# Two transformer blocks on eight cores: dummy matmuls, pad clearing and a DMA wait rearranged at the head, dummy matmuls taken out at the end of the first attention

## The chip, the cores and the metric

One Trainium2 chip, all 8 cores. Each core runs the whole program on its own eighth of `x`, without talking to the others. The metric is the device time of the slowest core in microseconds (us). The work of a core is written by hand for five engines: PE (TensorE, with its weight loads shown as PEld), DVE (VectorE), ACT (ScalarE), POOL (GpSimd) and SP (SyncE, which here only issues DMAs). Engines meet through semaphores: `wait_ge(s, n)` holds an engine's own queue until semaphore `s` has reached `n`.

## The reference

Each core has `x` of 256 tokens by 256 features and a condition vector of 256. Two blocks follow each other, and each does

    mod = silu(c) @ wmod            # six vectors of 256: shift, scale, gate, twice
    h = layernorm(x) * (1 + scale_a) + shift_a
    x = x + gate_a * attention(h)
    h = layernorm(x) * (1 + scale_b) + shift_b
    x = x + gate_b * ffn(h)

Block 0 has plain softmax attention with 16 heads of 16 and a rotary embedding, then a mixture of 16 experts (176 wide, the best 6 of a softmax). Block 1 has differential attention and a gated FFN of 1024. The change touches only the start of block 0 (modulation, layer norm, QKV projection) and the last instructions of its attention.

## The kernel before

**Order.** Nothing is planned by a program: `program()` has one function per engine, and each engine carries out its list in the order in which it is written.

**SP's list at the head** (L1589 to L1601, then `weights_load`, L751): the condition vector; the columns of wmod for the shift, 256 KB (L1590, semaphore `columns_in`) and for the scale, 256 KB (L1591, `scale_in`); the Q and K half of the projection weights, 512 KB (L1593, `w_in`), the V part, 256 KB (L1594, `wv_in`); the rest of wmod, 1 MB (L1595); `wo` (L1596); the rest of the constants (L1597); four small tables; then the FFN weight tiles of 384 KB, of which the first four have free slots. ACT's list begins with two DMAs of its own, `x` (256 KB, L1668, `x_in`) and the first constants with the identity matrix (80 KB, L1669, `consts_in`).

**PE's list at the head** (L1624 to L1638): 14 dummy matmuls of 512 columns on a tile of zeros (`keep_clock`, L107: `keep_clock(pe, c, bank, count)` does `count` of them, into a PSUM bank that nobody reads), the shift half of the modulation (`modulation_tensor`, L153, 8 matmuls), 2 dummies, the scale half (8 more), the four transposes of the normalised `x` (`norm_tensor`, L265), 2 dummies, the QKV projection (`qkv_tensor_project`, L308, 16 matmuls; the first 8 need `w_in`, the rest `wv_in`), the turning of Q and K (`qkv_tensor_turn`, L434), and attention 0.

**DVE's list at the head**: the zeros for the dummies (L1773), EPS, two memsets of half of `k_pad` each (64 partitions by 2048 elements, L1777), the layer norm's statistics (L236, L240), the normalised `x` in two halves (`ln_xn`, L245), shift and scale out of PSUM (L163, L164), and half of `h` (L279). `k_pad` holds the keys of the even heads in the upper 64 partitions of one half and of the odd heads in the lower 64 partitions of the other; the other 64 partitions of each half must be zero. They are written once, and PE asks for them (`pads_set`) only ahead of attention 0.

**ACT's list at the head**: its two DMAs, the Silu of the condition vector (L1671), the loading of the table with Ln and Exp (L1672), the reciprocal deviation as Ln and Exp (L254, L257), the other half of `h` (L272), then copies of the QKV products.

**POOL's list at the head**: it clears the stacks (L1731 to L1742), makes two casts that need the rest of the constants (L1745, L1746), splits FFN weight tiles into a high and a low part (L761, L767) and scales `wo` by the gate (L495), which has to wait for the gate.

**The end of attention 0** (`attention0_tensor`, L541 on). `keys(h)` makes the scores of head h (L583), ACT takes their exponentials (L670, `exp_done`), `values(g)` multiplies the four heads of group g with V (L595, 16 matmuls, some in pairs of 8 further up) and also yields the sums of the exponentials. DVE copies the sums (L707), ACT inverts them as Ln and Exp (L674, L679), DVE scales the output of the group (L714, `scaled`), and `project(g)` multiplies it with `wo` (L608, 4 matmuls) and adds to the block's output in PSUM. After the last head PE does: `project(0)`, a wait for `exp_done` of head 12, 3 dummies, `values(3)`, `project(1)`, `project(2)`, 2 dummies, `project(3)`. Then DVE adds the result to `x` (L474) and the second layer norm follows.

Of the kernel before, what the change touches and what calls it, by code (L numbers as in the profile page):

```python
# [21 lines left out]
F32 = mybir.dt.float32  # L22
# [4 lines left out]
ACT = mybir.ActivationFunctionType  # L27
# [3 lines left out]
P = 128  # L31
T, D = 256, 256
BT = T // P
KD = D // P
HW = 16
STACK = 4 * HW
HEADS = 16
# [66 lines left out]
def keep_clock(pe, c, bank, count):  # L104

    for _ in range(count):
        pe.matmul(c.ps[:, bank, :], c.warm[:, 0:P], c.warm[:, :], start=True, stop=True)  # L107
# [411 lines left out]
def key0_bank(h):  # L519
    return 1 - h % 2 if h < LATE0 else (4, 5, 0, 1)[(h - LATE0) % 4]  # L520
# [20 lines left out]
def attention0_tensor(pe, c, q, o, mo, next_mo):  # L541
    ps = c.ps

    def rows(h):


        wait_from_one(pe, o.max_done, h - 2)
        for qt in range(BT):
            mm = pe.matmul(ps[:, row0_bank(h), qt * T:(qt + 1) * T], c.q_rows[:, h // 2, qt * P:(qt + 1) * P],  # L549
                           c.k_pad[h % 2][:, h // 2, :], start=(qt == 0), stop=(qt == BT - 1), skip_group_check=True)  # L550
        mm.then_inc(o.scores_done, 1)

    def turn_maxima(g):

        pe.wait_ge(o.max_done, PER_GROUP * (g + 1))

        wait_from_one(pe, o.max_placed, 2 * g)
        for qt in range(BT):
            mm = pe.transpose(ps[0:HEADS, 6, qt * P:(qt + 1) * P], c.maxima[g][:, qt, :], c.ident)
        for qt in range(BT if g in SHARED else 0):  # L560
            mm = pe.matmul(ps[64:64 + HEADS, 6, qt * P:(qt + 1) * P], c.maxima[g][:, qt, :], c.ident,
                           start=(qt == 0), stop=(qt == BT - 1), skip_group_check=True)
        mm.then_inc(o.max_turned, 1)

    def keys(h):

        if h % PER_GROUP == 0:
            pe.wait_ge(o.max_placed, 2 * (h // PER_GROUP + 1))

        if h < LATE0:  # L570
            wait_from_one(pe, o.exp_done, h - 1)
            if h == 0:

                pe.wait_ge(o.max_done, 6)
            if h == 1:

                pe.wait_ge(next_mo.sems.mod_ready, 2 * (next_mo.i + 1))
        elif h < LATE0 + 2:
            pe.wait_ge(o.max_done, HEADS)
        else:  # L580
            pe.wait_ge(o.exp_done, h - 3)
        for kt in range(BT):
            mm = pe.matmul(ps[:, key0_bank(h), kt * T:(kt + 1) * T], c.k_pad[h % 2][:, h // 2, kt * P:(kt + 1) * P],  # L583
                           c.q_rows[:, h // 2, :], start=(kt == 0), stop=(kt == BT - 1), skip_group_check=True)
        mm.then_inc(o.keyed_done, 1)

    def values(g, tiles=range(BT)):

        pe.wait_ge(o.exp_done, PER_GROUP * (g + 1))

        wait_from_one(pe, o.scaled, g - 1)
        for kt in tiles:
            for j in range(PER_GROUP):
                h = PER_GROUP * g + j
                mm = pe.matmul(ps[VT * j:VT * (j + 1), 2 + g % 2, 0:T], q.v[:, kt, h, :],  # L595
                               c.probs[:, h % 8, kt * T:(kt + 1) * T], start=(kt == 0), stop=(kt == BT - 1),
                               skip_group_check=True)
        if BT - 1 in tiles:
            mm.then_inc(o.o_done, 1)

    def project(g):
        pe.wait_ge(o.scaled, g + 1)
        pe.wait_ge(o.wo_gated, g + 1)
        if g == 0:

            pe.wait_ge(o.max_placed, 2 * GROUPS)
        for t in range(BT):
            mm = pe.matmul(ps[:, y0_bank(t), 0:D], c.o[:, g, t * P:(t + 1) * P], c.wo[:, g, :],  # L608
                           start=(g == 0), stop=(g == GROUPS - 1), skip_group_check=True)
            if g == GROUPS - 1:  # L610
                mm.then_inc(o.y_done, 1)

    wait_rows(pe, q, 4)

    pe.wait_ge(q.v_copied, BT)
    for h in range(ROWS_AHEAD0):
        rows(h)
        if h < 2:
            qkv_tensor_turn(pe, c, q, 6 + h, 7 + h)
        elif h < 2 + 2 * KD:  # L620
            modulation_tensor(pe, c, next_mo, h - 2, h - 1)
        else:
            keep_clock(pe, c, 7, 1)
        if h == PER_GROUP:

            wait_rows(pe, q, len(q.plan))
            turn_maxima(0)
    for h in range(HEADS):
        if h < LATE0:
            keys(h)  # L630
        if h in TURN_AT:
            turn_maxima(1 + TURN_AT.index(h))
        if h == LATE0 - 1:
            keys(h + 1)
        if LATE0 <= h + 1 and h + 2 < HEADS:
            keys(h + 2)
        if h + ROWS_AHEAD0 < HEADS:
            rows(h + ROWS_AHEAD0)
        if h in VALUES_AT:
            g, kt = divmod(VALUES_AT.index(h), BT)  # L640
            values(g, (kt,))
        if h in (2, 3):
            gate_tensor(pe, c, mo, h - 2, h - 1)
        if h == PROJECT_AT:
            project(0)

            pe.wait_ge(o.exp_done, HEADS - 3)
    keep_clock(pe, c, key0_bank(HEADS - 4), 3)
    values(GROUPS - 1)
    for g in range(1, GROUPS - 1):  # L650
        project(g)
    keep_clock(pe, c, key0_bank(HEADS - 4), 2)
    project(GROUPS - 1)


# [805 lines left out]
def program(nc, args):  # L1461
    with ExitStack() as stack:
# [125 lines left out]
        def _(sp):  # L1588
            sp.dma_start(c.cond[:], args.cond).then_inc(cond_in, 16)  # L1589
            sp.dma_start(c.wmod[:, :, 0:D], args.wmod[0][:, :, 0:D]).then_inc(mo0a.columns_in, 16)  # L1590
            sp.dma_start(c.wmod[:, :, D:2 * D], args.wmod[0][:, :, D:2 * D]).then_inc(mo0a.scale_in, 16)  # L1591
            w_qkv0 = args.w_attn[0][:, 0:KD * QKV].rearrange("p (k n) -> p k n", k=KD)
            sp.dma_start(c.w_qkv[:, :, 0:512], w_qkv0[:, :, 0:512]).then_inc(q0.w_in, 16)  # L1593
            sp.dma_start(c.w_qkv[:, :, 512:QKV], w_qkv0[:, :, 512:QKV]).then_inc(q0.wv_in, 16)  # L1594
# [28 lines left out]
        @block.tensor  # L1623
        def _(pe):  # L1624
            pe.wait_ge(warm_set, 1)
            keep_clock(pe, c, 7, 14)
            pe.wait_ge(cond_silu_done, 1)
            modulation_tensor(pe, c, mo0a, 0, KD)
            keep_clock(pe, c, 7, 2)
            modulation_tensor(pe, c, mo0a, KD, 2 * KD)  # L1630
            pe.wait_ge(consts_in, 16)
            norm_tensor(pe, c, norm0a)
            keep_clock(pe, c, 7, 2)
            qkv_tensor_project(pe, c, q0)
            qkv_tensor_turn(pe, c, q0, 0, 6)
            pe.wait_ge(pads_set, 2)
            pe.wait_ge(fills, FILLS)
            attention0_tensor(pe, c, q0, o0, mo0a, mo0b)  # L1638

            keep_clock(pe, c, 2, 4)  # L1640
            pe.wait_ge(o0.x_added, BT)
            gate_tensor(pe, c, mo0b)
            norm_tensor(pe, c, norm0b)
            keep_clock(pe, c, 2, 4)
            router_tensor(pe, c, r, norm0b)
            pe.wait_ge(c.which_done, 1)
            mlp_tensor(pe, c, moe, lambda: router_tensor_turn(pe, c, r))

            keep_clock(pe, c, 2, 1)
            gate_tensor(pe, c, mo1a)  # L1650
            modulation_tensor(pe, c, mo1a)
            keep_clock(pe, c, 2, 2)
            norm_tensor(pe, c, norm1a)
            keep_clock(pe, c, 2, 4)
            qkv_tensor_project(pe, c, q1)
            qkv_tensor_turn(pe, c, q1, 0, len(q1.plan))
            pe.wait_ge(bf_done, 2)
            attention1_tensor(pe, c, q1, o1, mo1b)

            keep_clock(pe, c, 2, 4)  # L1660
            norm_tensor(pe, c, norm1b)
            gate_tensor(pe, c, mo1b)
            keep_clock(pe, c, 2, 2)
            mlp_tensor(pe, c, ffn, None)

        @block.scalar
        def _(a):
            a.dma_start(c.x[:], args.x).then_inc(x_in, 16)  # L1668
            a.dma_start(c.consts[:, 0:C_FIRST], args.consts[:, 0:C_FIRST]).then_inc(consts_in, 16)  # L1669
            a.wait_ge(cond_in, 16)  # L1670
            a.activation(flat(c.cond_silu), flat(c.cond), ACT.Silu).then_inc(cond_silu_done, 1)  # L1671
            a.preload_act_table_set("natural_log_exp_and_others")  # L1672
            a.wait_ge(eps_set, 1)
            norm_scalar_rstd(a, c, norm0a)
            norm_scalar(a, c, norm0a)
            for t in range(BT):
                qkv_scalar_plain(a, c, q0, t)
# [94 lines left out]
        def _(v):  # L1772
            v.memset(c.warm[:], 0.0).then_inc(warm_set, 1)  # L1773
            v.memset(c.eps[:], EPS).then_inc(eps_set, 1)
            for half in range(2):
                other = slice(64 * (1 - half), 64 * (1 - half) + 64)
                v.memset(c.k_pad[half][other, :, :].bitcast(F32), 0.0).then_inc(pads_set, 1)  # L1777
            norm_vector(v, c, norm0a, lambda t: v.wait_ge(x_in, 16))
            modulation_vector(v, c, mo0a)
            norm_vector_h(v, c, norm0a)  # L1780
# [154 lines left out]
```

## Time and profile before

| what | us |
|---|---|
| median of 3 runs | 191.03 (190.74 to 191.07) |
| the profiled execution | 191.0 |
| span of its slowest core (core 3), first to last instruction | 188.9 |
| the profiled execution's time outside that span | 2.1 |
| spans of the eight cores | 187.7 to 188.9 |

All rows and times in this document are those of the profiled execution, from the start of the core's span, and of core 3 unless another core is named. A row of the timeline has start, length, engine, line, operation, output and inputs, shapes, how many were merged into the row, and in brackets how long the engine was idle before it and what released it. The chain of waits follows the program back from its last instruction: at each step to what released that instruction, or to the one before it on its engine.

### The profile page before, as it was taken

Reading aid. Unit: us, or ns where it says so; the run is one execution under the profiler, and the core shown is the slowest. Engines: PE = TensorE matmul, PEld = TensorE weight load, DVE = VectorE, ACT = ScalarE, POOL = GpSimd, SP = SyncE. Lnnn points to the kernel's source line nnn. Section 1 sums busy time; section 2 is a strip of 40 time slices with the busy share of each in tenths; the row PEclk is TensorE's granted clock in tenths of the full one; section 3 lists DMA queues with packets and bytes.
Section 4 is the critical chain, followed back from the end, with each engine's and each line's share of the span. In section 5 each row is a group of like instructions: output and inputs, shape, how many; then the busy total and the mean of one; then the engine's idle time right before and its main releaser. Section 6 shows DMA issues by size and latency. Waiting matters only on the chain.

```text
span 188.9 us, 3917 instructions; the slowest of 8 cores (187.7 to 188.9 us)
## 1 busy us (share of the span) xinstructions
PE 174.3 (92%) x1386; PEld 138.3 (73%) x1386; DVE 120.7 (64%) x308; ACT 106.3 (56%) x232; POOL 93.5 (49%) x97
## 2 busy tenths in 40 slices
PE   7798999899799999999999997798999888999992
PEld 2355896456499999999998786565665555789982
DVE  5528896743767666555555899798664566655543
ACT  4327968692358666666666318915666873254340
POOL 8821992079408888888884045492366740000000
PEclk9999999999999999999999999999999999999999
DMA  4799642002502699889998000000000000000001
GB/s 112 206 304 309 208 142 71 3 2 83 149 18 68 156 253 257 249 234 265 266 272 251 25 0 0 3 2 2 1 5 1 4 2 0 3 0 0 3 0 56
DMA packets 9458, 18.82 MB, mean 100 GB/s; under 512 B 1440, under 2 KB 4288, under 8 KB 9440
## 3 DMA queue, kind: packets, MB, share of 16 engines
q1 hardware_dynamic: 9152, 18.24, 34.3%
q10 hardware_dynamic: 288, 0.34, 0.5%
q8 instruction: 11, 0.18, 0.4%
q14 instruction: 7, 0.06, 0.1%
HBM read 18.28 MB, written 0.26 MB: 98 GB/s over the span
## 4 chain that ended last, share of the span: by engine, by line
PE 71%; DVE 9%; ACT 7%; DMA 5%; issue 4%; SPq 1%; POOL 1%; DVEq 0%; ACTq 0%; POOLq 0%
PE ps L827 21%; PE ps L868 10%; PE ps L1178 5%; DMA wmod<-in_wmod 4%; PE ps L107 3%; PE ps L153 3%; PE ps L595 2%; PE ps L1167 2%; PE ps L308 2%; PE ps L583 2%; PE ps L549 2%; PE ps L608 2%; PE ps L1128 2%; PE ps L1211 2%; PE ps L434 2%
## 5 line engine op out<-in xcount | busy, mean ns | idle before, releaser
L767 POOL TENSOR_TENSOR w_lo<-w_raw,w_hi 128x768 fp32r<-128x768 f32 x30 | 55.3, 1849 | 25.6 <-ACT w_hi L759 17.3
L827 PE MATMUL ps<-q_rows,w_hi 128*128 128x256 f32 x240 | 44.5, 284 | 0.0
L827 PEld LDWEIGHTS ps<-q_rows,w_hi 128*128 128x128 f32 x240 | 37.4, 192 | 0.4 <-issue 0.4
L827 PE MATMUL ps<-q_rows,w_lo 128*128 128x256 f32 x120 | 33.7, 283 | 0.0
L868 PE MATMUL ps<-w_hi,q_rows 128*128 128x256 f32 x120 | 26.2, 285 | 0.5 <-DVE q_rows L912 0.5
L759 ACT ACTIVATE w_hi<-w_raw 128x768 fp32r<-128x768 f32 x24 | 20.0, 844 | 9.3 <-PE ps L868 9.3
L827 PEld LDWEIGHTS ps<-q_rows,w_lo 128*128 128x128 f32 x120 | 23.0, 192 | 0.0
L868 PEld LDWEIGHTS ps<-w_hi,q_rows 128*128 128x128 f32 x120 | 20.7, 191 | 0.9 <-DVE q_rows L912 0.9
L904 DVE TENSOR_TENSOR ps<-probs,ps 128x256 f32<-128x256 f32 x22 | 9.4, 429 | 17.9 <-PE ps L857 17.8
L107 PE MATMUL ps<-warm 128*128 128x512 bf16 x58 | 18.6, 420 | 1.3 <-DVE warm L1773 1.3
L1438 POOL TENSOR_SCALAR_AFFINE_SELECT probs<-probs 128x256 f32<-128x256 f32 (+1 forms) x24 | 11.7, 490 | 13.5 <-ACT probs L1281 13.4
L880 ACT ACTIVATE probs<-ps 128x256 f32<-128x256 f32 x30 | 11.5, 384 | 11.7 <-PE ps L827 11.7
L899 DVE TENSOR_TENSOR probs<-probs,ps 128x256 f32<-128x256 f32 x30 | 12.6, 420 | 7.9 <-ACT probs L880 6.3
L1281 ACT ACTIVATE probs<-ps 128x512 f32<-128x512 f32 x24 | 13.7, 584 | 6.1 <-PE ps L1167 5.4
L868 PE MATMUL ps<-w_lo,q_rows 128*128 128x256 f32 x60 | 17.0, 283 | 0.0
L700 DVE TENSOR_REDUCE maxima<-ps 128x2 f32<-128x512 f32 x16 | 10.5, 689 | 2.3 <-PE ps L549 2.2
L1333 DVE TENSOR_REDUCE unit_maxima<-ps 128x2 f32<-128x512 f32 x16 | 10.4, 685 | 2.0 <-PE ps L1130 1.6
L868 PEld LDWEIGHTS ps<-w_lo,q_rows 128*128 128x128 f32 x60 | 11.5, 192 | 0.0
L308 PE MATMUL ps<-w_attn,h 128*128 128x256 f32 (+2 forms) x48 | 10.9, 383 | 0.3 <-ACT h L272 0.3
L670 ACT ACTIVATE probs<-ps 128x512 f32<-128x512 f32 x16 | 9.0, 593 | 3.3 <-PE ps L583 3.2
L107 PEld LDWEIGHTS ps<-warm 128*128 128x128 bf16 x58 | 6.1, 109 | 6.1 <-issue 2.5
L308 PEld LDWEIGHTS ps<-w_attn,h 128*128 128x128 f32 x48 | 7.9, 190 | 3.6 <-issue 1.9
(179 smaller groups left out, 353.1 us busy)
## 6 DMA issues: line engine op xcount, KB each, us to landing
w_raw<-in_w_tiles SPq DMA_DIRECT2D x30, 384.0 KB, 5.0
wmod<-in_wmod SPq DMA_DIRECT2D x8, 256.0 KB, 5.7
w_attn<-in_w_attn SPq DMA_DIRECT2D x4, 320.0 KB, 6.0
w_attn<-in_w_attn SPq DMA_DIRECT2D x2, 512.0 KB, 10.1
wmod<-in_wmod SPq DMA_DIRECT2D x1, 1024.0 KB, 11.0
x_tokens<-in_x ACTq DMA_DIRECT2D x1, 256.0 KB, 3.4
w_attn<-in_w_attn SPq DMA_DIRECT2D x1, 256.0 KB, 8.4
q_rows<-max_rows SPq DMA_DIRECT2D x16, 2.0 KB
```

Source lines behind the costliest of these rows:

```text
L107: pe.matmul(c.ps[:, bank, :], c.warm[:, 0:P], c.warm[:, :], start=True, stop=True)
L308: mm = pe.matmul(c.ps[:, bank, at:at + hi - lo], c.h[:, k, t * P:(t + 1) * P], c.w_qkv[:, k, lo:hi], start=(k == 0), stop=(k == KD - 1))
L700: v.tensor_reduce(c.maxima[h // PER_GROUP][:, :, h:h + 1], ps[:, row0_bank(h), :].rearrange("p (q k) -> p q k", q=BT), AX.X, ALU.max).then ...
L759: eng.activation(w.hi[t % W_SLOTS][:], w.raw[:, t % RAW_SLOTS, :], ACT.Copy).then_inc(w.hi_done, 1)
L767: g.tensor_tensor(w.lo[t % W_SLOTS][:], w.raw[:, t % RAW_SLOTS, :], w.hi[t % W_SLOTS][:].bitcast(F32), ALU.subtract)\
L827: mm = pe.matmul(c.ps[:, up_bank(n), part * T:(part + 1) * T], a[:, at:at + P], b[:, k, :], start=(first and e == 0), stop=(last and e == ...
L868: mm = pe.matmul(c.ps[:, y_bank(t), 0:D], a[:, n % 2, t * P:(t + 1) * P], b[:, 2 * KD * P:], start=(n == m.first and e == 0), stop=(n == m ...
L880: a.activation(c.silu[:, n % 2, :], c.ps[:, up_bank(n), 0:T], ACT.Silu).then_inc(m.sems.silu_done, 1)
L899: v.tensor_tensor(c.act[:, n % 2, :], c.silu[:, n % 2, :], c.ps[:, up_bank(n), T:2 * T], ALU.mult)\
L1281: a.activation(c.probs[:, m % PROB_SLOTS, :], ps[:, key_bank(m), :], ACT.Exp, scale=SCALE).then_inc(o.exp_done, 1)
L1333: v.tensor_reduce(o.maxima[p][:, 1, i:4:2], by_half(bank), AX.X, ALU.max).then_inc(o.max_done, 1)
L1438: g_.affine_select(out=at, in_=at, compare_op=ALU.is_ge, fill=0.0, base=0, pattern=[[0, count], [1, P]], channel_multiplier=-1).then_inc(o ...
```

## The change

At the head, SP waits for `x` before it issues the projection weights and everything behind them; PE does the transposes of the normalised `x` ahead of the scale half of the modulation, and the four dummies there stand at other places; of the two clearings of `k_pad`, one stays on DVE and the other goes to ACT in four pieces (64 partitions by 2 x 256, each a copy of the zeros), one before the Silu and three after the reciprocal deviation; PE therefore waits for `pads_set` of 5 in place of 2. At the end of attention 0, the wait for `exp_done` of head 12 and both groups of dummies (3 and 2) are gone.

```diff
@@ attention0_tensor
         if h == PROJECT_AT:
             project(0)
-
-            pe.wait_ge(o.exp_done, HEADS - 3)
-    keep_clock(pe, c, key0_bank(HEADS - 4), 3)
     values(GROUPS - 1)
     for g in range(1, GROUPS - 1):
         project(g)
-    keep_clock(pe, c, key0_bank(HEADS - 4), 2)
     project(GROUPS - 1)
@@ sync
             sp.dma_start(c.wmod[:, :, D:2 * D], args.wmod[0][:, :, D:2 * D]).then_inc(mo0a.scale_in, 16)
+            sp.wait_ge(x_in, 16)
             w_qkv0 = args.w_attn[0][:, 0:KD * QKV].rearrange("p (k n) -> p k n", k=KD)
             sp.dma_start(c.w_qkv[:, :, 0:512], w_qkv0[:, :, 0:512]).then_inc(q0.w_in, 16)
@@ tensor
             modulation_tensor(pe, c, mo0a, 0, KD)
-            keep_clock(pe, c, 7, 2)
-            modulation_tensor(pe, c, mo0a, KD, 2 * KD)
             pe.wait_ge(consts_in, 16)
             norm_tensor(pe, c, norm0a)
             keep_clock(pe, c, 7, 2)
+            modulation_tensor(pe, c, mo0a, KD, 2 * KD)
+            keep_clock(pe, c, 7, 2)
             qkv_tensor_project(pe, c, q0)
             qkv_tensor_turn(pe, c, q0, 0, 6)
-            pe.wait_ge(pads_set, 2)
+            pe.wait_ge(pads_set, 5)
@@ scalar
             a.dma_start(c.consts[:, 0:C_FIRST], args.consts[:, 0:C_FIRST]).then_inc(consts_in, 16)
+
+            def clear_pad(piece):
+                a.activation(c.k_pad[1][0:64, 2 * piece:2 * piece + 2, :], c.warm[0:64, :].rearrange("p (j n) -> p j n", j=2),
+                             ACT.Copy).then_inc(pads_set, 1)
+
+            a.wait_ge(warm_set, 1)
+            clear_pad(0)
             a.wait_ge(cond_in, 16)
             a.activation(flat(c.cond_silu), flat(c.cond), ACT.Silu).then_inc(cond_silu_done, 1)
             a.preload_act_table_set("natural_log_exp_and_others")
             a.wait_ge(eps_set, 1)
             norm_scalar_rstd(a, c, norm0a)
+            for piece in range(1, 4):
+                clear_pad(piece)
             norm_scalar(a, c, norm0a)
@@ vector
             v.memset(c.eps[:], EPS).then_inc(eps_set, 1)
-            for half in range(2):
-                other = slice(64 * (1 - half), 64 * (1 - half) + 64)
-                v.memset(c.k_pad[half][other, :, :].bitcast(F32), 0.0).then_inc(pads_set, 1)
+            v.memset(c.k_pad[0][64:P, :, :].bitcast(F32), 0.0).then_inc(pads_set, 1)
             norm_vector(v, c, norm0a, lambda t: v.wait_ge(x_in, 16))
```

## Rows read from the trace of the kernel before

**Rows 1.** The cores: span and mean granted TensorE clock.
```profile
core 1: 187.9 us, clock 0.996
core 3: 188.9 us, clock 1.000
```

**Rows 2.** Chain of waits, head: start us, length us, what.
```profile
1.99 7.16 DMA wmod<-in_wmod
9.29 1.08 PE ps L153 x8
...
10.91 0.57 ACT h L272
...
11.57 1.53 PE ps L308 x3
```

**Rows 3.** Timeline of core 1, PE: scale half of the modulation, first projection matmuls.
```profile
8.25 1.08 PE L153 MATMUL ps<-cond_silu,wmod 128*128 128x64 f32 x8
...
10.53 1.95 PE L308 MATMUL ps<-w_attn,h 128*128 128x512 f32 x4 [0.33 <-DVE h L279]
```

**Rows 4.** Timeline of the head, DVE and ACT.
```profile
3.95 1.76 DVE L1777 MEMSET k_pad<- 64x2048 f32 x1 [0.48 <-issue]
...
4.27 1.28 ACT L1672 ACT_TABLE_LOAD   x1
...
6.50 0.48 ACT L254 ACTIVATE ln_log_var<-ln_moments,eps 128x1 f32<-128x1 f32 x2 [0.95 <-DVE ln_moments L240]
...
7.11 0.73 DVE L245 TENSOR_SCALAR ln_xn<-x_tokens,ln_moments,ln_rstd 128x256 f32<-128x256 f32 x2 [0.46 <-ACT ln_rstd L257]
...
10.48 0.15 DVE L164 TENSOR_SCALAR scale0a<-ps 128x2 f32<-128x2 f32 x1
```

**Rows 5.** Timeline of the head, PE: first dummies, shift half, next two dummies.
```profile
1.26 5.14 PE L107 MATMUL ps<-warm 128*128 128x512 bf16 x14 [1.26 <-DVE warm L1773]
...
7.17 1.08 PE L153 MATMUL ps<-cond_silu,wmod 128*128 128x64 f32 x8 [0.78 <-DMA wmod<-in_wmod]
...
8.08 0.59 PE L107 MATMUL ps<-warm 128*128 128x512 bf16 x2
```

**Rows 6.** Timeline, ACT: an ACT copy as large as one piece of the pad.
```profile
19.03 0.59 ACT L445 ACTIVATE k_pad<-ps 64x512 fp32r<-64x512 f32 x1
```

**Rows 7.** DMA: issue of the projection weights, their landing, x's landing, one stretch's rate.
```profile
2.62 0.59 SPq L1593 DMA_DIRECT2D w_attn<-in_w_attn  x1
...
DMA to landing us min/median/max: 8.0/8.0/8.0
...
x_tokens<-in_x ACTq DMA_DIRECT2D x1, 256.0 KB, 3.4
...
4.00:5.00 1.00, 1.00 (x3) 0.30 (x2) 1.00 (x1) 0.93 (x2) 1.00 (x1) 1.00 0.40 56
```

**Rows 8.** Timeline, POOL: the scaling of wo.
```profile
38.76 2.81 POOL L495 TENSOR_TENSOR w_attn<-w_attn,gate0a 128x256 f32<-128x256 f32 x4 [9.32 <-DVE gate0a L206]
```

**Rows 9.** Chain of waits, end of attention 0.
```profile
41.08 1.06 PE ps L608 x4
42.14 0.65 PE ps L107 x3
42.79 1.00 PE ps L595 x16
43.79 1.93 PE ps L608 x8
45.71 0.43 PE ps L107 x2
46.14 0.45 PE ps L608 x2
```

**Rows 10.** Timeline, end of attention 0: the last exponentials, the last scaling.
```profile
40.86 1.08 ACT L670 ACTIVATE probs<-ps 128x512 f32<-128x512 f32 x2
...
45.23 0.42 DVE L714 TENSOR_TENSOR o<-ps,roped 128x256 f32<-128x256 f32 x1 [0.93 <-ACT roped L679]
```

## The prediction

> **What bounds the kernel now.** I read the spans of the cores first, then the chain of waits at the two places that the diff touches, then the timeline of each engine there, then the DMAs. The spans [rows 1] say which core sets the time: core 3 with 188.9, a full us above core 1. The chain and the timeline say why. On core 3 the first matmul of the QKV projection starts at 11.57 [rows 2], on core 1 at 10.53 [rows 3]: 1.04 apart, as the spans are. From there to the end both cores take the same 177.3 (188.9 - 11.57 and 187.9 - 10.53, up to rounding). So whatever makes the slowest core's projection start earlier or later comes out one for one at the end, and I can price the head by this one start.
>
> At the head the chain is a single DMA: the scale columns of wmod, issued at 1.99, land 7.16 later; PE takes them at 9.29, and h and the projection follow [rows 2]. The statistics of x are not on it: they wait for DVE's second pad clearing until 5.71, and the normalised x is done at 7.11 + 0.73 = 7.84 [rows 4], over 2 us before PE transposes it. At the end of attention 0 the chain runs through PE alone, and two of its pieces are dummies, 0.65 at 42.14 and 0.43 at 45.71 [rows 9].
>
> **The end of attention 0.** Removed: five dummies and a wait. Values of group 3 need the last exponentials, which end at 40.86 + 1.08 = 41.94 [rows 10], and a PE that has left project(0), at 42.14 [rows 9]. So the three dummies cover no wait, and values(3) moves ahead by their 0.65. The copy of the sums, the inversion and the last scaling hang on it and move along: the scaling ends at 45.23 + 0.42 = 45.65 now [rows 10], then at 45.00. Project(1) and (2) end at 45.71 - 0.65 = 45.06 [rows 9], so project(3) finds its operand just ready, and the other two dummies' 0.43 goes as well: 1.08 in all. The margin of 0.06 is less than a handover: from the end of h (10.91 + 0.57 = 11.48) to the first matmul on it (11.57) go 0.09 [rows 2]. I take 1.0; the ends are 0.65 (the second pair only becomes a wait for the scaling) and 1.1. The removed wait for head 12's exponential held the dummies alone, since values(3) waits for head 15's.
>
> **The order at the head.** In place of scale half, transposes, h it is transposes, scale half, h. With the scale half at 9.29 as now, DVE has the scale out at 10.48 + 0.15 = 10.63 [rows 4]; h then starts some 0.08 later in place of 10.91: 0.2 gained. The transposes need the normalised x at 7.84 or earlier and PE is free of the shift half at 8.08 [rows 5], so they (at most 0.54, what lies between 9.29 + 1.08 = 10.37 and h at 10.91 [rows 2]) and the two dummies (0.59 [rows 5]) lie in the stretch in which PE waits for the landing anyway, and end by 9.21, before 9.29. Only if the scale columns land sooner does this order become the limit: with the shift half straight behind the warm-up (1.26 + 5.14 = 6.40) [rows 5] and the normalised x at 7.8, the transposes go from 7.9 to 8.4, the two dummies 0.43 more [rows 9], and the scale half can start at about 8.8, 0.5 before 9.29, so 0.7 in all.
>
> **The pads.** DVE loses one memset of 1.76 [rows 4]; the statistics then start when x lands, at 0.80 + 3.4 = 4.2 [rows 7], not 5.71. ACT gets four copies of 0.59 [rows 6]. The first stands ahead of the Silu, behind a semaphore of DVE's first memset (set before PE's dummies start at 1.26), and ACT has room there. Whether Copy as ACT's first function brings a table load of its own no row shows: nothing, or one more of 1.28 as at 4.27 [rows 4]. I take one, since that load too stands at a change of function: Ln then starts near 6.4 in place of 6.50, so the earlier statistics bring nothing, and nothing is lost. Without it Ln starts about 5.6 and the normalised x is ready near 6.9, which is on the chain only if the columns too land by 8.4, for another 0.4. The last three copies follow the deviation (about 7.1 now) and end near 8.9, with h not due before 10.6: hidden, and with 1.7 to spare. PE asks for five pads only ahead of attention 0, when the keys are already being copied into the pad, at 19.03 [rows 6].
>
> **The wait on SP.** It holds back nine transfers and the FFN tiles behind them; the two wmod transfers on the chain go out before it, and ACT's queue is not touched. The Q and K weights go out at about 4.3 in place of 2.62 [rows 7], and all behind them up to 1.7 later. Who waits for these: PE for Q and K, which landed at 2.62 + 8.0 = 10.6, 0.95 before use. V's weights are needed only after eight matmuls. Constants and FFN tiles feed POOL, which has 9.32 of idle time before it scales wo [rows 8]: hidden, and without that cover a delay of 1.7 would reach project(0). What the wait does to landings no row shows. From 4 to 5 us the DMA engines are busy for 0.40 of the time and move 56 GB/s (the row's last two numbers) [rows 7], with both wmod transfers pending: they do not wait for bandwidth then, so fewer transfers in flight may free them or not. Bounds for the scale columns: no change (0.2 gained at the head) to soon enough that PE's order decides (0.7). Bounds for Q and K: no later than now, since they queue behind wmod anyway, to 1.7 later. I take 0.35 for the head, nearer to no change, as the one row that I have is of a transfer that crawled without filling the engines.
>
> **Sum.** 1.0 + 0.35 = 1.35 less: the profiled 191.0 (188.9 and 2.1 around it) becomes 189.65. The median of the runs is 191.03, 0.03 above, so 189.7. With the ends of the terms, 0.65 + 0.2 and 1.1 + 0.7, this case runs from 189.2 to 190.2; with no second table load and columns by 8.4 it would reach 188.8, which needs both at once.
>
> **The rivals.**
> *The weights come late.* If landing follows issue with the same 8.0, Q and K land at 12.3, the projection starts at 12.35 in place of 11.57, 0.8 later, and of the 1.0 at the end 0.2 is left: 190.8. It decides from a landing past 11.3 on. For it: 8.0 was the time from issue with the queue in this state [rows 7]. Against it: these weights stood behind wmod, whose second part landed only at 9.15 [rows 2], so most of their 8.0 was a queue that the later issue would find shorter. The Trainium skill speaks for this rival: "DMA: Bandwidth & Descriptors", section "Rules for kernel authors", wants a DMA issued early and waited for late, so that its fixed setup is covered. By that rule the time would be the 190.8.
> *PE's clock falls (slower).* The dummies are PE's work just before the second layer norm, where PE waits for DVE and ACT. If the clock drops to 1.2 GHz there and has to be earned back, one such climb costs what the warm-up shows: 14 dummies in 5.14 [rows 5], where two take 0.43 at 2.4 GHz [rows 9], so 3.0 for 14: 2.1 lost. Then 189.7 + 2.1 = 191.8. It decides from one fall on. Against it: the four dummies that stand behind project(3) stay, the work around the removed ones closes up without leaving a gap over 0.1, and core 3's mean clock is 1.000 [rows 1]. For it speaks the Trainium skill, "TensorE: Matmul & The Clock Gate", Part 1: the slow clock is the default, and activity releases it. By that rule alone every dummy has a use; the row of a full clock only shows that with the dummies it holds.
> *The head gives nothing or loses a little* (the scale columns slip, or ACT's extra work delays h), with the end worth only 0.65: about 190.7 to 191.0, no change.
>
> **How the numbers follow.** The forecast's case has 0.74. Late weights have 0.13, spread around 190.8: 0.03 of it faster, 0.07 within 0.2%, 0.03 slower. The clock has 0.06, all slower; the empty head has 0.07, within 0.2%. About 0.2% (0.38 us) is what a measurement of this kernel can tell from no change. So faster 0.77, same 0.14, slower 0.09. The range goes from 189.0, between the forecast's low end and that joint best, up to 190.9, which takes in most of the late weights.
>
> **What the profile after would show.** End: no dummies between L608 and L595; values(3) within 0.1 of project(0)'s end; project(3) within 0.2 of the last scaling; from the projection's start to the end of project(3) 34.0, where it is 35.0 (46.14 + 0.45 - 11.57). Head: L265 ahead of the second L153, h within 0.1 of the scale's copy, projection at 10.7 to 11.4 on the slowest core, Q and K landed before that; L236 at about 4.3; one table load more on ACT; POOL's idle time before L495 still several us. I am wrong if PE waits for w_attn at L308, if the scale columns land after 9.3, or if the clock is not full between 42 and 56.

## The result, and the profile after

The changed kernel takes 192.26 us (median of 4 runs, 192.21 to 192.48), the kernel before 191.05 (190.74 to 191.24) beside it: a ratio of 1.0067 [1.005, 1.0085]. It is slower by 1.2, where 1.3 less was forecast. Ratios, here and below, leave out executions in which one die as a whole was over 1% slower than the other at a lower clock: three of the five of *End alone*, and one of 205.76 of *POOL moved out of the way*. The profiled execution after took 192.27; its slowest cores are 3 and 6. The change shifts line numbers: from the end of attention 0 to the head's lists they are four smaller (POOL's subtraction L767 is now L763, the scaling L714 now L710).

The cores after, span and mean granted TensorE clock:

```profile
core 3: 190.4 us, clock 0.979
...
core 6: 190.4 us, clock 0.980
core 7: 187.9 us, clock 1.000
```

[rows 1] had core 3 at 188.9 with a clock of 1.000. Six cores are now between 187.9 and 188.4, quicker than the slowest before; two are 2 us behind, and their clock is the one thing that differs in this view. In the other three runs one or two cores stood out in the same way, not always the same ones (core 3; cores 1 and 4; core 2), with spans of 190.4 to 190.5 and clocks of 0.979 or 0.980.

Where the clock is missing, by stretches, after: the stretch, its length, busy time and count for PE, PEld, DVE, ACT, POOL, then the granted clock, the DMA share and GB/s; first core 3, then core 7:

```profile
core 3: us, PE busy (x) PEld busy (x) DVE busy (x) ACT busy (x) POOL busy (x), PEclk, DMA share, GB/s
40.00:49.30 9.30, 7.47 (x49) 4.78 (x46) 5.48 (x15) 3.02 (x10) 8.25 (x7) 1.00 0.28 85
49.30:56.10 6.80, 6.80 (x30) 5.87 (x28) 4.14 (x21) 2.88 (x5) 0.00 (x0) 0.50 0.20 58
56.10:62.00 5.90, 5.90 (x52) 5.88 (x51) 3.39 (x10) 3.94 (x9) 3.07 (x2) 1.00 0.01 3
...
49.30:56.10 6.80, 6.62 (x53) 5.81 (x51) 4.67 (x23) 4.17 (x8) 0.00 (x0) 1.00 0.17 58
```

In the middle stretch core 3 runs at 0.50 of full speed, the lower of the two levels (1.2 GHz), and gets 30 matmuls done where core 7 gets 53 done. Both had started the projection at the same time (10.53 and 10.54) and the transposes of the second layer norm at 48.69; they end at 190.4 and 187.9. So one fall costs 2.5. It comes 0.6 behind the start of the transposes, for which PE had waited 1.82.

The chain of waits of core 3 after, head: start, length, what.

```profile
3.67 1.28 ACT L1675
...
5.18 1.28 ACT L1676
6.47 0.01 issue
6.48 0.48 ACT ln_log_var L254 x2
...
7.08 0.42 DVE ln_xn L245
...
7.64 0.67 PE ps L265 x4
...
8.74 0.85 PE ps L153 x8
...
9.88 0.57 ACT h L272
...
10.53 2.82 PE ps L308 x6
```

Against [rows 2], the DMA of wmod is gone from the chain: nothing at the head of core 3 waits for a transfer any more. The chain now runs through ACT's table loads (L1675 is the Silu's, L1676 that of Ln and Exp; the first pad copy has one more ahead of them, at 1.73), the normalised x (7.08, as in [rows 4]) and PE's new order. The projection starts at 10.53 to 10.94 over the eight cores; it was 10.46 to 11.57. The latest, core 0, is the only one whose projection a transfer releases: its Q and K weights, issued at 4.41, take 6.40, and PE starts at 10.94 after 0.58 of idle time, where the others wait 0.51 or 0.52 for h.

The end of attention 0 and what follows, timeline of core 3 after:

```profile
43.53 0.42 DVE L710 TENSOR_TENSOR o<-ps,roped 128x256 f32<-128x256 f32 x1 [0.93 <-ACT roped L675]
...
44.01 0.73 PEld L608 LDWEIGHTS ps<-w_attn,o 128*128 128x128 f32 x4 [0.40 <-DVE o L710]
...
44.75 0.85 DVE L474 TENSOR_TENSOR x_tokens<-x_tokens,ps 128x256 f32<-128x256 f32 x2 [0.79 <-PE ps L608]
...
46.18 0.41 DVE L240 BATCH_NORM_AGGREGATE ln_moments<-ln_stats 128x2 f32<-128x6 f32 x2
...
46.69 1.80 POOL L763 TENSOR_TENSOR w_lo<-w_raw,w_hi 128x768 fp32r<-128x768 f32 x1
...
47.05 1.91 DVE L245 TENSOR_SCALAR ln_xn<-x_tokens,ln_moments,ln_rstd 128x256 f32<-128x256 f32 x2 [0.46 <-ACT ln_rstd L257]
...
48.69 0.81 PE L265 MATMUL ps<-consts_t,ln_xn 128*128 128x128 f32 x4 [1.82 <-DVE ln_xn L245]
...
49.30 1.91 PE L107 MATMUL ps<-warm 128*128 128x512 bf16 x4
```

and the same place in the kernel before, also core 3:

```profile
46.61 0.85 DVE L474 TENSOR_TENSOR x_tokens<-x_tokens,ps 128x256 f32<-128x256 f32 x2 [0.95 <-PE ps L608]
...
47.74 1.80 POOL L767 TENSOR_TENSOR w_lo<-w_raw,w_hi 128x768 fp32r<-128x768 f32 x1
48.05 0.41 DVE L240 BATCH_NORM_AGGREGATE ln_moments<-ln_stats 128x2 f32<-128x6 f32 x2
...
48.91 1.10 DVE L245 TENSOR_SCALAR ln_xn<-x_tokens,ln_moments,ln_rstd 128x256 f32<-128x256 f32 x2 [0.46 <-ACT ln_rstd L257]
...
49.75 0.76 PE L265 MATMUL ps<-consts_t,ln_xn 128*128 128x128 f32 x4 [1.01 <-DVE ln_xn L245]
```

The head is out of the comparison when each time is counted from the core's own first projection matmul (11.57 before, 10.53 after):

| from the projection's start | before | after |
|---|---|---|
| the last scaling starts | 33.66 | 33.00 |
| the sum into x starts (L474) | 35.04 | 34.22 |
| the statistics' last step (L240) | 36.48 | 35.65 |
| POOL's subtraction ends | 37.97 | 37.96 |
| the transposes start (L265) | 38.18 | 38.16 |

The change gained 0.82 up to the statistics and nothing from the transposes on. In between stands the normalised x: two halves of 128x256, 0.73 together at the head [rows 4], 1.91 here. The first half alone takes 1.59 (0.78 before) and ends 0.15 behind POOL's subtraction, 48.64 against 48.49. The eight halves of the program's four layer norms, shortest, median and longest in ns, before and after:

```profile
L245 DVE TENSOR_SCALAR ln_xn<-x_tokens,ln_moments,ln_rstd x8: 401/412/779, 7.1 to 165.2; 128x256 f32<-128x256 f32 x8
...
L245 DVE TENSOR_SCALAR ln_xn<-x_tokens,ln_moments,ln_rstd x8: 402/410/1586, 7.1 to 166.7; 128x256 f32<-128x256 f32 x8
```

POOL's list hangs on the gate, which hangs on the projection, and not on the end of attention 0, so it did not move: the gate starts 26.62 after the projection before and 26.60 after. What DVE was early for, it spent waiting for POOL, and PE with it: the gap ahead of the transposes went from 1.01 to 1.82, on all eight cores (1.78 to 1.82).

The Trainium skill, "SBUF — State Buffer", section "Who interferes with whom", has the rule for this: DVE, in the two-port modes that a tensor_scalar can enter, and GpSimd contend for one pair of ports, and "Whoever issues first gets the shared pair for the whole instruction"; the other blocks fully. The rows agree: the subtraction starts at 46.69, the normalised x at 47.05.

### The profile page after: what moved, and what is told of

It reads as the page before. It is cut to its first block, busy times and chain, and to the rows that moved or that the text cites. A ratio compares the mean times of both kernels' runs of the same rounds, so it can differ in the third digit from the quotient of the medians.

```text
span 190.4 us, 3906 instructions; the slowest of 8 cores (187.9 to 190.4 us)
## 1 busy us (share of the span) xinstructions
PE 175.8 (92%) x1376; PEld 141.0 (74%) x1381; DVE 120.1 (63%) x307; ACT 109.7 (58%) x237; POOL 93.6 (49%) x97
## 4 chain that ended last, share of the span: by engine, by line
PE 73%; ACT 9%; DVE 9%; issue 5%; POOL 1%; DMA 1%; ACTq 0%; SPq 0%; DVEq 0%; POOLq 0%
PE ps L823 24%; PE ps L864 10%; PE ps L1174 5%; PE ps L153 3%; PE ps L107 3%; PE ps L595 2%; PE ps L608 2%; PE ps L1163 2%; PE ps L308 2%; PE ps L549 2%; PE ps L1124 2%; PE ps L583 2%; PE ps L1207 2%; PE ps L434 2%; PE ps L265 1%
## 5 line engine op out<-in xcount | busy, mean ns | idle before, releaser
L763 POOL TENSOR_TENSOR w_lo<-w_raw,w_hi 128x768 fp32r<-128x768 f32 x30 | 55.3, 1848 | 28.3 <-ACT w_hi L755 20.0
L823 PE MATMUL ps<-q_rows,w_hi 128*128 128x256 f32 x240 | 46.3, 292 | 0.0
L823 PEld LDWEIGHTS ps<-q_rows,w_hi 128*128 128x128 f32 x240 | 39.0, 200 | 0.4 <-issue 0.4
L823 PE MATMUL ps<-q_rows,w_lo 128*128 128x256 f32 x120 | 34.6, 290 | 0.0
L823 PEld LDWEIGHTS ps<-q_rows,w_lo 128*128 128x128 f32 x120 | 23.9, 199 | 0.0
L107 PE MATMUL ps<-warm 128*128 128x512 bf16 x48 | 16.1, 442 | 1.4 <-DVE warm L1779 1.3
```

Source lines behind the costliest of these rows:

```text
L763: g.tensor_tensor(w.lo[t % W_SLOTS][:], w.raw[:, t % RAW_SLOTS, :], w.hi[t % W_SLOTS][:].bitcast(F32), ALU.subtract)\
L823: mm = pe.matmul(c.ps[:, up_bank(n), part * T:(part + 1) * T], a[:, at:at + P], b[:, k, :], start=(first and e == 0), stop=(last and e == ...
```

## The experiments

Two theories stood at the start. **G**: the loss is made at the end of attention 0, by the longer gap ahead of the transposes of the second layer norm, behind which the clock falls; the head gained. **H**: the loss comes with the head. Each kernel is compared with the kernel before on the same chip.

**Head alone**: the changed kernel with the wait and both groups of dummies back at the end of attention 0.

```diff
+            pe.wait_ge(o.exp_done, HEADS - 3)
+    keep_clock(pe, c, key0_bank(HEADS - 4), 3)
     values(GROUPS - 1)
     for g in range(1, GROUPS - 1):
         project(g)
+    keep_clock(pe, c, key0_bank(HEADS - 4), 2)
     project(GROUPS - 1)
```

> The changed head with the end of attention 0 as before (five dummies and the wait back). Theory G (the gap): taking out the dummies lets PE reach the second layer norm 0.8 us sooner, but the first half of the normalised x still ends when POOL's third weight split ends, so PE's gap ahead of the transposes grows from 1.0 to 1.8 us, and in that gap the clock of one or two of the eight cores falls, for 2.3 us. Then this kernel has a gap of 1.0, full clock on all cores, and the head's gain alone: the projection starts at 10.9 on the slowest core where it was 11.57, so 190.4 (190.2 to 190.6). Theory H (the head is the cause: PE does its start-up work in another order and the clock is the worse for it): clock falls stay, 192.0 to 192.4.

Measured: 190.29 against 190.70, 0.9981 [0.997, 0.9991]; in 11 runs every core's clock was between 0.995 and 1.000, and the spans of the profiled one are 188.0 to 188.4. The head is worth 0.4, and H falls.

**End alone**: the kernel before, with only the end of attention 0 changed (the reverse of the diff above).

> The head of before with only the end of attention 0 changed. Theory G: gap of 1.8 us ahead of the transposes, the first half of the normalised x 1.6 us long, no gain at the end on a core with a full clock (transposes 38.2 after the projection's start, as before), and 2.3 more on the one or two cores whose clock falls: 192.5 to 193.3, slower than the whole change by the head's 0.6. Theory H: full clock, 190.0 to 190.4.

Measured: 193.18 (192.95 to 193.53) against 190.70, 1.0128 [1.0109, 1.0148]; two to four cores fall in every run. The timeline and the stretches of core 1, which took 190.9:

```profile
49.09 0.76 PE L265 MATMUL ps<-consts_t,ln_xn 128*128 128x128 f32 x4 [1.81 <-DVE ln_xn L245]
```

```profile
49.00:50.00 1.00, 0.91 (x5) 0.57 (x6) 0.39 (x3) 0.05 (x1) 0.00 (x0) 0.87 0.11 22
50.00:56.00 6.00, 6.00 (x26) 5.29 (x25) 3.79 (x20) 2.60 (x5) 0.00 (x0) 0.50 0.19 62
```

The same gap and the same fall, without any of the head's changes. So G holds: the removal at the end of attention 0 is enough for the loss. Here, too, only some of the cores fall (1, 3 and 6 in the profiled execution), though all eight have a gap of 1.81 or 1.82.

**The gap filled**: the changed kernel with 8 dummies in place of 4 behind attention 0.

```diff
             attention0_tensor(pe, c, q0, o0, mo0a, mo0b)
-            keep_clock(pe, c, 2, 4)
+            keep_clock(pe, c, 2, 8)
```

> The whole change with eight dummies in place of four behind the last projection of attention 0, in the gap. Theory G: they fill 0.86 of the 1.8 us, the gap ahead of the transposes is 1.0 again, the clock is full on all cores; nothing else moves, since the normalised x comes when POOL lets it: 190.5 (190.3 to 190.8), the whole change less its clock falls. Rival W (PE needs the removed dummies' work before the last projection, wherever the gap is): falls stay, 192.0 to 192.4.

Measured: 190.26 against 190.70, 0.9981 [0.9969, 0.9994], and no fall in 11 runs. Core 3, timeline:

```profile
45.10 1.89 PE L107 MATMUL ps<-warm 128*128 128x512 bf16 x8
46.82 1.03 PE L173 MATMUL ps<-wmod,cond_wide 128*128 128x256 f32 x4
48.80 0.76 PE L265 MATMUL ps<-consts_t,ln_xn 128*128 128x128 f32 x4 [0.95 <-DVE ln_xn L245]
```

The four dummies fill 0.9 of the wait, the gap is 0.95, and the transposes come no later. The time is that of the head alone to 0.03. So the removal at the end of attention 0 has two separate effects: a gain of 0.82 that is worth nothing as long as DVE waits for POOL, and the fall, which comes with the gap.

**POOL held back**: POOL waits for the normalised x before its sixth split, so that DVE is first.

```diff
+                if t == EARLY_SPLITS - 1:
+                    g.wait_ge(norm0b.sems.xn_done, 2 * BT)
                 weights_hi(g, w, t, False)
                 weights_lo(g, w, t)
```

> The whole change, and POOL waits for both halves of the normalised x of the second layer norm before its third weight split. Theory G: the first half takes 0.41 instead of 1.59, the transposes come 0.8 sooner, the gap ahead of them is 1.0 or a little less as before the change, the clock stays full on all cores, and the end's gain is now on the path: 188.4 + 2.1 - 0.8 = 189.7 (189.5 to 190.0). Rival P (the halves are slow for a reason of DVE's own, or the dummies' work and not the gap holds the clock): the half stays near 1.6, or the clock still falls on a core or two and the time is 191.4 or more.

Measured: 190.57 against 190.70, 0.9994 [0.9984, 1.0004]; no fall. The clock came out as expected, the time did not. Core 4, timeline:

```profile
47.40 0.73 DVE L245 TENSOR_SCALAR ln_xn<-x_tokens,ln_moments,ln_rstd 128x256 f32<-128x256 f32 x2 [0.46 <-ACT ln_rstd L257]
...
47.87 0.76 PE L265 MATMUL ps<-consts_t,ln_xn 128*128 128x128 f32 x4 [0.65 <-DVE ln_xn L245]
...
49.10 1.81 POOL L763 TENSOR_TENSOR w_lo<-w_raw,w_hi 128x768 fp32r<-128x768 f32 x1
49.32 1.74 DVE L796 CAST q_rows<-h 128x256 fp32r<-128x256 f32 x1
...
51.78 0.19 DVE L1004 TENSOR_REDUCE top_logit<-ps 128x2 f32<-128x32 f32 x1
```

The normalised x is back at 0.73 and the gap at 0.65. But POOL's subtraction now starts just ahead of DVE's next copy, the cast of h, which takes 1.74 in place of 0.29 (core 3 after) and ends at 51.06, again 0.15 behind POOL. The same wait came back one instruction later and took the gain: the reduction of the router's logits (L1004) starts 40.89 after the projection, where it starts at 40.77 on core 3 of the kernel before. The removed dummies are gone here, too, and with a gap of 0.65 no core fell in 11 runs; so the clock hangs on the gap, and not on these dummies as such.

**POOL moved out of the way**: the changed kernel, with the scaling of wo placed behind all six early splits, so that the splits are over before the layer norm.

```diff
-                    g.wait_ge(wo_in, 16)
-                    for f in range(GROUPS):
-                        gate_weights(g, c, o0, f, mo0a)
                 weights_hi(g, w, t, False)
                 weights_lo(g, w, t)
+            g.wait_ge(wo_in, 16)
+            for f in range(GROUPS):
+                gate_weights(g, c, o0, f, mo0a)
```

> The whole change, and POOL does its last three early weight splits in the idle time in which it waits for the gate, and scales wo after them instead of before. Theory G, with what the run before this one showed (POOL's subtraction of the low part holds back whichever DVE operation from SBUF to SBUF meets it): with POOL idle at the second layer norm, both halves of the normalised x take 0.41, the rounding of h takes 0.3 and not 1.7, the gap ahead of the transposes is 0.7, the clock full, and the transposes come 37.0 after the projection's start instead of 38.2. So 1.2 less than the change without its clock falls: 190.5 - 1.2 = 189.3 (189.0 to 189.7). Rival (the split only moves the hold to DVE's work ahead of the gate, or wo comes late for the first projection): 190.0 to 190.6.

Measured: 189.43 against 190.66, 0.9928 [0.9915, 0.9941]: faster than both kernels. On six cores the transposes now start 37.0 to 37.5 after the projection; on cores 3 and 5 only after 37.85 and 37.80. Core 5, timeline:

```profile
36.59 1.83 POOL L763 TENSOR_TENSOR w_lo<-w_raw,w_hi 128x768 fp32r<-128x768 f32 x1
...
37.14 1.57 DVE L206 SCALAR_TENSOR_TENSOR gate0a<-gate_sign,gate_size 128x256 f32<-128x256 f32 x1
```

There the sixth split holds DVE's gate, which takes 1.57 (1.62 on core 3) where it takes 0.42 undisturbed, as on core 1 here, the only core without a hold (0.72 to 1.24 on the other five); the scaling of wo waits for that gate.

**The same move in the kernel before**, where the first half of the normalised x took 0.78 and could gain at most 0.37:

> The kernel before with the same move on POOL and nothing else. Theory G: the first half of the normalised x goes from 0.79 to 0.41, so the second layer norm and all behind it come 0.4 sooner: 190.7 - 0.4 = 190.3 (190.1 to 190.5). Rival as above: 190.7 or more.

Measured: 190.53 against 190.66, 0.999 [0.9981, 0.9998]. Less than expected. The normalised x takes 0.73 or 0.74 on all cores, and on five of them the transposes start 37.8 after the projection, 0.4 sooner; but the gate takes 0.53 to 0.92 on five cores. Core 6, one of these, has its transposes at 38.18, as before, and is the slowest with 188.1: there POOL's own splits come late, the sixth subtraction runs from 37.53 for 1.89, and the scaling of wo starts at 39.38 without idle time ahead of it, not held by the gate. So the gain of the previous run is not a gain of POOL's order alone; it needs an end of attention 0 that is early.

**Scaling only ahead of the sixth split**, so that POOL is in no subtraction at the gate nor at the layer norm:

```diff
-                    g.wait_ge(wo_in, 16)
-                    for f in range(GROUPS):
-                        gate_weights(g, c, o0, f, mo0a)
+                if t == EARLY_SPLITS - 1:
+                    g.wait_ge(wo_in, 16)
+                    for f in range(GROUPS):
+                        gate_weights(g, c, o0, f, mo0a)
                 weights_hi(g, w, t, False)
```

> The whole change, and on POOL the scaling of wo comes one place later in the list than the fourth and fifth weight splits, ahead of the sixth alone. The run with all three splits ahead of the gate gained 1.2 on most cores, but on the slowest two DVE's last gate operation (two operands in SBUF) was held 1.6 us by the sixth split, and 0.6 to 0.8 were lost again. Theory G: with two splits ahead of the gate POOL waits for it as before, the sixth split ends near 43.2, before the second layer norm, and no DVE operation from SBUF to SBUF meets a split there: transposes 37.0 after the projection's start on every core, clock full: 189.1 (188.8 to 189.3). Rival (the projections wait for wo, or the sixth split meets another DVE operation): 189.4 or more.

Measured: 189.16 (188.97 to 189.25) against 190.63, 0.9923 [0.991, 0.9935], as expected; no fall, and all spans of the profiled execution between 186.8 and 187.2. Core 5, timeline:

```profile
37.33 0.42 DVE L206 SCALAR_TENSOR_TENSOR gate0a<-gate_sign,gate_size 128x256 f32<-128x256 f32 x1
37.90 2.80 POOL L495 TENSOR_TENSOR w_attn<-w_attn,gate0a 128x256 f32<-128x256 f32 x4 [3.05 <-DVE gate0a L206]
...
41.55 1.81 POOL L763 TENSOR_TENSOR w_lo<-w_raw,w_hi 128x768 fp32r<-128x768 f32 x1
...
47.25 0.73 DVE L245 TENSOR_SCALAR ln_xn<-x_tokens,ln_moments,ln_rstd 128x256 f32<-128x256 f32 x2 [0.46 <-ACT ln_rstd L257]
47.72 0.76 PE L265 MATMUL ps<-consts_t,ln_xn 128*128 128x128 f32 x4 [0.65 <-DVE ln_xn L245]
```

The last subtraction ends at 43.36, long before 47.25. The transposes start 36.96 to 37.06 after the projection over the eight cores, 1.2 sooner than on core 3 before and after: the 0.82 of the change and the 0.37 by which the normalised x had been held all along. This removal of dummies keeps its full clock, since the gap is 0.65.

**The head, part by part.** The next three are made from the kernel with the head alone (190.29).

Without SP's wait:

```diff
-            sp.wait_ge(x_in, 16)
```

> The changed head with the end of attention 0 as before, and SP's wait for x taken out. Theory L (the wait is what lets the two wmod transfers land sooner): shift and scale columns land as in the kernel before, near 7 and 8 to 9.2; the scale half starts as late as 9.2 on the slowest core, projection at 11.3 there, 190.6 to 190.8. Rival O (the order alone does it, landings vary by themselves): landings as with the wait (5 and 7.5), 190.2 to 190.4.

Measured: 190.72 against 190.66, 1.0012 [0.9995, 1.0029]. Core 7, timeline of PE:

```profile
9.50 1.08 PE L153 MATMUL ps<-cond_silu,wmod 128*128 128x64 f32 x8 [0.74 <-DMA wmod<-in_wmod]
...
11.52 0.67 PE L308 MATMUL ps<-w_attn,h 128*128 128x512 f32 x1 [0.51 <-ACT h L272]
```

The scale columns are late again, up to 9.4 where they landed by 7.8 with the wait, and the projection starts at 10.53 to 11.52. So the wait is what brings these columns sooner, and without it the head's 0.4 is gone. One run of ten took 192.42, with core 3 at a clock of 0.988; it was not profiled.

With PE's old order (scale half, then transposes):

> The changed head with the end of attention 0 as before, and PE's order at the head as before (scale half ahead of the transposes). The columns land by 7.8, so the scale half is no longer held by PE's wait for the normalised x: shift half, dummies and scale half follow each other, and the transposes end later only where the normalised x at 7.8 is the last. Theory L: projection at 10.3 to 10.8, 0.0 to 0.3 sooner than with the new order, 190.0 to 190.3. Rival O (the order is the gain): 0.3 later, 190.5 to 190.7.

Measured: median 190.13 against 190.66, 1.000 [0.9969, 1.003]. The projection starts sooner than in the new order, at 9.45 to 10.67, so the new order is not where the gain is. But three of ten runs took 192.0 to 192.5, with one core at a clock of 0.987 or 0.988, and these bring the ratio to 1.000; the other seven took 189.75 to 190.40. None of the three was profiled: where that core lost its clock is open.

With both pad clearings on DVE again (ACT's first copy goes too, and PE waits for `pads_set` of 2):

```diff
-            for piece in range(1, 4):
-                clear_pad(piece)
...
+            for half in range(2):
+                other = slice(64 * (1 - half), 64 * (1 - half) + 64)
+                v.memset(c.k_pad[half][other, :, :].bitcast(F32), 0.0).then_inc(pads_set, 1)
```

> The changed head with the end of attention 0 as before, and the pads as before (both cleared by DVE, none by ACT, PE asking for two). Theory: the move to ACT is worth nothing, because its first copy brought ACT a table load of its own (1.28 us), so Ln starts at 6.48 where it started at 6.50. Undone, the statistics start at 5.6 again, Ln at 6.5, the projection at the same 10.5 on cores with an early clock: 190.3 (190.1 to 190.5), as with the changed head. Rival: ACT or DVE has less room than that and the move is part of the gain: projection 0.3 later, 190.6.

Measured: 190.64 against 190.63, 1.000 [0.9991, 1.0009]; the expectation missed. Core 2, timeline:

```profile
6.50 0.48 ACT L254 ACTIVATE ln_log_var<-ln_moments,eps 128x1 f32<-128x1 f32 x2 [1.71 <-DVE ln_moments L240]
...
7.39 1.08 PE L153 MATMUL ps<-cond_silu,wmod 128*128 128x64 f32 x8 [1.27 <-DMA wmod<-in_wmod]
```

The deviation is ready as before, so DVE's memset costs nothing there. But the shift columns landed at 5.6 to 7.25 over the cores, where the head alone had them at 4.7 to 5.6. Whether ACT's shorter list is the cause stays open: with all four copies on ACT, in the run with the scaling ahead of the sixth split, they landed at 4.85 to 6.85.

One table load less on ACT, on the kernel that scales wo ahead of the sixth split (189.16): ACT's first pad copy moves to the other three.

```diff
-            a.wait_ge(warm_set, 1)
-            clear_pad(0)
...
-            for piece in range(1, 4):
+            a.wait_ge(warm_set, 1)
+            for piece in range(4):
                 clear_pad(piece)
```

> As the run beside it, and ACT's first pad copy moved behind the reciprocal deviation to the other three, so that no copy stands ahead of the Silu. Theory: ACT is back to two table loads at the head, Ln starts at 5.6 and the normalised x ends at 6.9 where it was 7.8; on cores whose clock rises early the projection starts at 10.0 to 10.3 in place of 10.53, but the slowest cores are those whose clock rises at 6.5 to 7.2 and whose dummies last until 7.2, and they start at 10.7 to 11.0 either way: 189.0 (188.8 to 189.2), at most 0.2 less than the run beside it. Rival (the head of every core hangs on the normalised x): 0.5 less.

Measured: 189.32 (188.77 to 189.32) against 190.63, 0.9923 [0.991, 0.9937]: no difference. Some cores start the projection at 9.99 to 10.12, but the slowest still at 10.85 to 10.95: core 0 behind shift columns that land at 7.0, core 4 behind first dummies that last until 7.25, core 1 behind its Q and K weights (10.95, after 1.30 of idle time).

## Why the prediction was wrong

**The end of attention 0 (1.0 less): the step that failed.** Up to the statistics it was near: 0.82, between the ends 0.65 and 1.1. The first three dummies brought 0.66; of the second pair's 0.43 only 0.16 came, because PE now waits 0.40 for the last scaling ahead of project(3) (44.01 in the timeline), as the lower bound had it. What failed is the look for what is late next. The step followed PE to project(3) and stopped there, as if DVE, free, would simply start sooner. POOL was asked only one question, whether wo's scaling is late [rows 8]. In the kernel before, the normalised x at 48.91 already took 1.10 where the same instruction takes 0.73 in [rows 4]: a timeline row of a DVE instruction that is longer at one place than at another, with a POOL subtraction beside it, pointed to a hold and to POOL; the runs in which POOL's list is moved show it. The hold alone leaves the end at no gain: with the gap filled the time is 190.26, with the head alone 190.29.

**The clock (0.06): the rival that came true.** It was priced at 2.1 for one fall; one fall costs 2.5 here. Its argument against was that "the work around the removed ones closes up without leaving a gap over 0.1". That looked only at the removed dummies' own place. The gap that mattered is the next one, ahead of the transposes, and it took over what the change gained: 1.01 became 1.82. The mean clock of 1.000 in [rows 1] was true with a gap of 1.01 and said nothing on 1.82. The Trainium skill's rule that the slow clock is the default and activity releases it ("TensorE: Matmul & The Clock Gate", Part 1) agrees with core 3, at 0.50 behind a wait of 1.82 and at 1.00 again after a stretch of matmuls. In this execution the other six cores had the same wait and kept 1.00, and in each of the four runs only one or two fell; why these is open. The metric is the slowest core, so a fall on any of eight is paid.

**The head (0.35 less): right in size, in part by luck.** The head alone gives 0.4. The 0.35 was chosen between two bounds, nearer to no change; what came is the upper bound's case and more. The scale columns landed at 7.0 to 8.3, sooner than on core 3 before (9.15), PE's own order became the limit, and core 3's projection moved from 11.57 to 10.53, by 1.04 where that bound had 0.7. The program gets less, as other cores are now the latest: 10.85 on core 2 and 10.94 on core 0, whose first dummies last until 7.35 and 7.37 (6.40 on core 3 before). For the slowest core 10.7 to 11.4 was forecast. The extra table load came (at 1.73, ahead of the first pad copy), and Ln started at 6.48 (6.4 forecast). The second half of the constants, the FFN tiles and wo were hidden, as said: POOL's idle time ahead of L495 is 7.48.

**The late weights (0.13): came on one core, and small.** The Q and K weights landed at 9.2 to 10.8, and only core 0's projection waited for them, some 0.07 longer than for h, where the rival had 0.8. Holding them back was the very thing that paid, 0.4 (the run without SP's wait). With the rule of the Trainium skill to issue a DMA early ("DMA: Bandwidth & Descriptors", "Rules for kernel authors") this run does not agree. The margin is small: in the run with the head alone, core 4's projection was released by these weights (11.04, after 0.74 of idle time, where others wait 0.51 for h), in the run with one table load less, core 1's (10.95, after 1.30).

**The sum.** Forecast: 1.35 less than a span of 188.9. Measured, in spans: without a fall the slowest core would be at 188.4, 0.5 less, all of it the head's; core 3, which without a fall would stand where core 7 does (187.9), pays 2.5 and ends at 190.4.

## What to carry to other kernels

When a wait is shortened, follow the saved time to the next instruction of the other engines, and compare the duration of each instruction on that way with the same instruction elsewhere in the trace: a DVE row that is too long and ends with a POOL row beside it is held by it, and an earlier DVE only waits longer. Before dummy matmuls go, write down PE's longest gap behind them as it will be, not as it is; a gain that ends in a wait of PE makes that gap longer. A rearrangement on POOL that costs nothing there (scaling of wo before the sixth split) made the removal pay, 0.9923 [0.991, 0.9935].

## What was not expected of the hardware

A DVE instruction behind a POOL subtraction ended 0.15 after it (L245 and L796; 0.28 or 0.29 for the gate L206), whatever its own length: 1.57 to 1.74 where 0.29 to 0.42 is its own time. All eight cores had the same gap of 1.8 and ran the same list, and one to four of them lost the clock (on core 3 to 0.50 for 6.8), not the same ones each time. Holding back later DMA issues until x had landed brought the two transfers ahead of them home sooner: the scale columns by up to 1.6 (7.8 against 9.4 on the latest core, head alone with and without the wait).
